# Attention and feed-forward block on eight cores: value loads issued ahead of value stores, a reordered first supertile, and six feed-forward tiles moved beside the last four attention chunks

### Which function is being tuned?

```python
x = L0_attn_x                                  # (4, 8192, 1024) float32
# attention: D_MODEL 1024, N_HEADS 16, D_LATENT 256, HEAD_DIM 64
q = (x @ Wq + bq).reshape(B, T, H, Dh)
kv = ((x @ Wdown + bdown) @ Wup + bup).reshape(B, T, H, 2 * Dh)
k, v = jnp.split(kv, 2, axis=-1)
att = jnp.einsum('bthd,btgd->bthg', q, k) / jnp.sqrt(jnp.float32(Dh))
att = jax.nn.softmax(att, axis=-1)
out = jnp.einsum('bthg,btgd->bthd', att, v).reshape(B, T, D)
x = _layernorm(x + out @ Wout + bout, axis=-1)
# feed-forward: HIDDEN 3072, int32 weights, scale 1/127
gate = jnp.einsum('bsd,hd->bsh', x, wg)
up = jnp.einsum('bsd,hd->bsh', x, wu)
h = jax.nn.silu(gate) * up
x = _layernorm(x + jnp.einsum('bsh,dh->bsd', h, wd), axis=-1)
```

### Which lines change?

1. V of chunk i is loaded at the start of SyncE's step i, ahead of that step's stores; before, V of chunk i - 1 was loaded in step i, behind the stores of step i - 1. The values of the next supertile are projected one chunk in each step, keys later.
2. The first supertile projects latent, keys and queries, and its scores follow; its values are projected beside chunk 0, into four buffers. Loads at the start are reordered (keys' weights ahead of queries', biases behind the first input, the second supertile's input at once).
3. Six gate and up tiles run beside chunks 28 to 31, and five, as before, in the tail behind chunk 31. The up weights load in three groups more before chunk 28, in the order MORD in which buffers come free; the hidden tiles h get other places (HOFF). ScalarE changes its function table back and forth for them.
4. VectorE's small operations are put in another order, and the product `rc2` is done on GpSimd.

```diff
...
-HPOS = ([16, 17, 18, 19] + [12, 13] + [20, 21, 22, 23] + [14, 15] + [8, 9, 10, 11] +
-        [0, 1, 2, 3] + [4, 5, 6, 7])
+MORD = [14, 15, 16, 17, 8, 9, 0, 1, 2, 3, 4, 5, 6, 7, 10, 11, 12, 13, 18, 19, 20, 21, 22, 23]
+HOFF = ([25792 + 512 * k for k in range(4)] + [20480, 20992] +
+        [512 * k for k in (16, 17, 18, 19, 12, 13, 20, 21, 22, 23, 14, 15, 8, 9, 10, 11, 0, 1)])
+EARLY = 6
...
-    ([("lat", 0, 0), ("lat", 1, 0)], [("q", 0, 0), ("k", 0, 0), ("k", 1, 0)]),
-    ([("q", 1, 0), ("v", 0, 0), ("v", 0, 1)], [("q", 2, 0), ("q", 3, 0)]),
-    ([("q", 4, 0), ("k", 2, 0), ("k", 3, 0)],
-     [("v", 1, 0), ("q", 5, 0), ("v", 1, 1), ("k", 4, 0), ("v", 2, 0)]),
-    ([("q", 6, 0), ("k", 5, 0), ("k", 6, 0)],
-     [("v", 2, 1), ("q", 7, 0), ("k", 7, 0), ("v", 3, 0), ("v", 3, 1)]),
+    ([("lat", 0, 0), ("lat", 1, 0)], [("q", 0, 0), ("v", 0, 0), ("v", 0, 1)]),
+    ([("q", 1, 0), ("v", 1, 0), ("v", 1, 1)], [("q", 2, 0), ("q", 3, 0)]),
+    ([("q", 4, 0), ("k", 0, 0), ("k", 1, 0)],
+     [("v", 2, 0), ("q", 5, 0), ("k", 2, 0), ("v", 2, 1), ("k", 3, 0)]),
+    ([("q", 6, 0), ("k", 4, 0), ("k", 5, 0)],
+     [("k", 6, 0), ("q", 7, 0), ("k", 7, 0), ("v", 3, 0), ("v", 3, 1)]),
 ]
-QTR = [first + then for first, then in HALVES]
-USES = [u for quarter in QTR for u in quarter]
-NU = len(USES)
-QBASE = [sum(len(x) for x in QTR[:k]) for k in range(4)]
-def on_act(kind, a):
-    return kind == "lat" or (kind == "q" and a != 3) or (kind == "k" and a >= 2)
-def on_dve(kind, a):
-    return not on_act(kind, a)
-ABEF = [sum(on_act(u[0], u[1]) for u in USES[:n]) for n in range(NU + 1)]
-VBEF = [sum(on_dve(u[0], u[1]) for u in USES[:n]) for n in range(NU + 1)]
-def a_through(n):
-    return (n // NU) * ABEF[NU] + ABEF[n % NU + 1]
-def v_through(n):
-    return (n // NU) * VBEF[NU] + VBEF[n % NU + 1]
-LAST_Q = max(n for n, u in enumerate(USES) if u[0] in "qk")
+HEADS = ([("lat", 0, 0), ("lat", 1, 0)] + [("k", a, 0) for a in range(8)] +
+         [("q", a, 0) for a in range(8)])
+VALUES = [("v", a, b) for a in range(4) for b in range(2)]
...
+def slots():
+    plan, n = {}, 0
+    for i in range(-1, NCH):
+        st = i // 4 + 1
+        first, then = [], []
+        if i == -1:
+            first = [(0,) + u for u in HEADS]
+        elif i == 0:
+            first = [(0,) + u for u in VALUES] + [(1,) + u for u in HALVES[0][0]]
+            then = [(1, "q", 0, 0)]
+        elif i == 1:
+            first = [(1, "q", 1, 0)] + [(1, "v", a, b) for a in range(2) for b in range(2)]
+            then = [(1,) + u for u in HALVES[1][1]]
+        elif st < NST:
+            first = [(st,) + u for u in HALVES[i % 4][0]]
+            then = [(st,) + u for u in HALVES[i % 4][1]]
+        k = len(first)
+        numbered = [(n + j,) + u for j, u in enumerate(first + then)]
+        plan[i] = numbered[:k], numbered[k:]
+        n += len(numbered)
+    return plan
...
+def on_act(st, kind, a):
+    if kind == "lat":
+        return True
+    if st == 0:
+        return kind != "v" and a % 2 == 0
+    return (kind == "q" and a != 3) or (kind == "k" and a not in (3, 6))
...
+XLAST = [max(u[0] for u in USES if u[1] == st and u[2] in ("lat", "q")) for st in range(NST)]
+LATENT = [max(u[0] for u in USES if u[1] == st and u[2] == "lat") for st in range(NST)]
+QKLAST = [max(u[0] for u in USES if u[1] == st and u[2] in ("q", "k")) for st in range(NST)]
...
-        h = sb("h", O0, 12288, BF16)
+        h = sb("h", O0, 27840, BF16)
...
-        r2 = [sb(f"r2_{i}", O0 + 36864 + 4096 * i, 1024, F32) for i in range(3)]
+        r2 = [sb(f"r2_{i}", O0 + o, 1024, F32) for i, o in enumerate((36864, 4096, 45056))]
...
+        def values_of(c):
+            return x1[c - 2] if c in (2, 3) else vtok[c % 2]
...
+                def first_latent():
+                    for c in range(8):
+                        if c % 2 == 0:
+                            pe.wait_ge(d_xp[c // 2], 16)
+                        for a in range(2):
+                            if c == 0:
+                                pe.wait_ge(d_wdl[a], 16)
+                            mm = pe.matmul(PR[a][:, :],
+                                           wdl[:, a * 1024 + c * 128:a * 1024 + (c + 1) * 128],
+                                           xT[0][:, c * 512:(c + 1) * 512],
+                                           start=(c == 0), stop=(c == 7))
+                            if c == 7:
+                                mm.then_inc(p_pr, 1)
...
+                beside = {NCH - 4: ([(gate, 0), (up, 0)], [(gate, 1)]),
+                          NCH - 3: ([(up, 1), (gate, 2)], [(up, 2)]),
+                          NCH - 2: ([(gate, 3), (up, 3)], [(gate, 4)]),
+                          NCH - 1: ([(up, 4), (gate, 5)], [(up, 5)])}
...
+                    first, then = PLAN[i]
+                    if i < 0:
+                        first_latent()
+                        first = first[2:]
+                    hidden_first, hidden_then = beside.get(i, ([], []))
                     for u in first:
                         project(*u)
+                    for product, n in hidden_first:
+                        product(n)
                     if i >= 2:
                         weigh_values(i - 2)
                     if i >= 3:
                         project_out(i - 3)
                     for u in then:
                         project(*u)
+                    for product, n in hidden_then:
+                        product(n)
                     if i >= 4:
                         turn(i - 4)
...
+                beside = {NCH - 4: ([], [0, 1]), NCH - 3: ([2], []), NCH - 2: ([3], [4]),
+                          NCH - 1: ([5], [])}
...
+                    first, then = PLAN[i]
+                    gates_first, gates_then = beside.get(i, ([], []))
                     if i >= 0:
                         pick_even(i)
                     for u in first:
-                        if on_act(u[2], u[3]):
+                        if on_act(*u[1:4]):
                             evict(*u)
+                    for n in gates_first:
+                        silu(n)
                     if i >= 2:
                         collect(i - 2)
                     if i >= 5:
                         turned(i - 5)
+                    if i > NCH - 4:
+                        act.preload_act_table_set(EXP_SET)
                     if i >= 0:
                         exps(i)
                     for u in then:
-                        if on_act(u[2], u[3]):
+                        if on_act(*u[1:4]):
                             evict(*u)
-                act.preload_act_table_set(SILU_SET)
+                    if i >= NCH - 4:
+                        act.preload_act_table_set(SILU_SET)
+                    for n in gates_then:
+                        silu(n)
...
+                        if c == 0 and b == 0:
+                            ve.wait_ge(d_bv, 16)
+                        if c >= 4 and b == 0:
+                            ve.wait_ge(d_vs[(c - 2) % 4], 128 * ((c - 2) // 4 + 1))
...
-                    ve.wait_ge(v_rc, c + 1)
-                    if c >= 1:
-                        ve.wait_ge(g_p, c)
-                    ve.tensor_tensor(rc2[:, :].rearrange("p (n e) -> p n e", e=2),
-                                     rc[:, :].unsqueeze(2).broadcast_to([128, 16, 2]),
-                                     par.unsqueeze(1).broadcast_to([128, 16, 2]),
-                                     ALU.mult).then_inc(v_r2c, 1)
...
+                    elif n == EARLY + 6:
+                        ve.wait_ge(p_av, NCH)
+                    elif n == EARLY + 12:
+                        ve.wait_ge(g_x1, NCH - 2)
+                    elif n == EARLY + 16:
+                        ve.wait_ge(g_x1, NCH - 1)
...
+                beside = {NCH - 4: ([], [0]), NCH - 3: ([1], [2]), NCH - 2: ([], [3]),
+                          NCH - 1: ([4], [5])}
...
+                    amid, last = beside.get(i, ([], []))
                     if i >= 1:
-                        sums(i - 1)
+                        total(i - 1)
                     if i >= 0:
-                        pick_odd(i)
-                    for u in early:
+                        pick_odd(i, 0)
+                    if i >= 1:
+                        inverse(i - 1)
+                    if i >= 0:
+                        for b in range(1, 4):
+                            pick_odd(i, b)
+                    for u in early[:1]:
+                        evict(*u)
+                    if i >= 0:
+                        largest(i)
+                    for u in early[1:]:
                         evict(*u)
                     if i >= 1:
                         turn(i - 1, 0)
                         turn(i - 1, 1)
+                    for n in amid:
+                        hidden(n)
...
+                def values_out(i):
+                    for n, st, kind, a, b in (PLAN[i][0] + PLAN[i][1] if i < NCH else []):
+                        if kind == "v" and b == 1:
```

(147 more changed lines are left out.)

161 lines of the change are left out of this document (74 added, 87 removed).

### What does the profiler show before the change?

The page is one execution under the profiler, slowest core; times in us unless marked ns, Lnnn a source line. Parts: engine busy times, 40 slices in busy tenths (PEclk is TensorE's granted clock), DMA queues, the critical chain, the costliest instruction groups (busy, mean ns, idle before and its releaser), DMA issues.

```text
span 1508.5 us, 26023 instructions; the slowest of 8 cores (1492.9 to 1508.5 us)
## 1 busy us (share of the span) xinstructions
PE 1395.1 (92%) x9216; PEld 708.6 (47%) x9216; DVE 557.9 (37%) x987; ACT 415.4 (28%) x770; POOL 281.7 (19%) x421
## 2 busy tenths in 40 slices
PE   4689898898966999999999999999999999999996
PEld 2456565565633444444444444444444444444443
DVE  1267786687775422212222222222221122222222
ACT  1355565566644211111111111111111201111110
POOL 2125554455555800000100000000010000000000
PEclk9899999999987999999999999999999999999998
DMA  9677878976659990200200110020030011011001
GB/s 145 107 145 162 175 135 173 176 135 145 156 126 183 172 196 27 77 1 15 98 1 1 56 56 1 36 78 0 15 98 1 1 68 45 0 45 40 1 22 63
DMA packets 112955, 119.71 MB, mean 79 GB/s; under 512 B 74688, under 2 KB 74688, under 8 KB 110656
## 3 DMA queue, kind: packets, MB, share of 16 engines
q1 hardware_dynamic: 98864, 84.99, 20.5%
q0 software_dynamic: 13968, 33.07, 15.1%
HBM read 109.14 MB, written 41.94 MB: 100 GB/s over the span
## 4 chain that ended last, share of the span: by engine, by line
PE 78%; DMA 7%; SPq 6%; DVE 4%; issue 3%; POOL 1%; ACT 0%; DVEq 0%; POOLq 0%; ACTq 0%
PE S L396 22%; PE PR L375 21%; PE PR L366 21%; PE S L336 6%; SPq L757 6%; PE PR L262 4%; DMA v_s<-vtok 2%; DMA V<-v_s 2%; DMA wupv<-wupv 2%; PE S L320 1%; DVE st L616 1%; DVE Sc L569 1%; PE PR L282 1%; DMA x1t_s<-x1t 1%; PE PR L274 1%
## 5 line engine op out<-in xcount | busy, mean ns | idle before, releaser
L375 PE MATMUL PR<-x1Tb,wu 128*128 128x512 bf16 x1536 | 362.8, 379 | 0.2 <-ACT sil L501 0.2
L366 PE MATMUL PR<-x1Tb,wg 128*128 128x512 bf16 x1536 | 362.9, 379 | 0.0
L396 PE MATMUL S<-wdn,h 128*128 128x512 bf16 x1536 | 332.8, 379 | 0.0
L675 DVE TENSOR_TENSOR h<-PR,sil 128x512 bf16<-128x512 f32 x192 | 132.8, 692 | 517.7 <-PE PR L375 512.6
L501 ACT ACTIVATE sil<-PR 128x512 bf16<-128x512 f32 x192 | 114.6, 597 | 572.1 <-PE PR L366 572.0
L375 PEld LDWEIGHTS PR<-x1Tb,wu 128*128 128x128 bf16 x1536 | 150.2, 98 | 181.7 <-issue 0.6
L396 PEld LDWEIGHTS S<-wdn,h 128*128 128x128 bf16 x1536 | 150.3, 98 | 181.2
L366 PEld LDWEIGHTS PR<-x1Tb,wg 128*128 128x128 bf16 x1536 | 150.2, 98 | 180.7
L927 POOL TENSOR_TENSOR vep<-mv,bias_sb 128x1 f32<-128x1 f32 x32 | 6.1, 192 | 932.9 <-DVE mv L719 932.9
L262 PE MATMUL PR<-xT,wq 128*64 128x256 bf16 x2048 | 125.0, 278 | 10.8 <-ACT Q L450 10.7
L707 DVE SCALAR_TENSOR_TENSOR r<-S,x1k 128x512 f32<-128x512 f32 x64 | 44.3, 692 | 231.5 <-PE S L396 231.5
(11 more groups left out here) (55 smaller groups left out, 819.9 us busy)
## 6 DMA issues: line engine op xcount, KB each, us to landing
xk<-x SPq DMA_DIRECT2D x32, 512.0 KB, 4.7
y<-r SPq DMA_DIRECT2D x32, 512.0 KB, 2.6
v_s<-vtok SPq DMA_DIRECT2D x256, 32.0 KB, 3.0
V<-v_s SPq DMA_DIRECT2D x32, 256.0 KB, 4.3
x_s<-x SPq DMA_DIRECT2D x32, 256.0 KB, 6.0
x1t_s<-x1t SPq DMA_DIRECT2D x32, 256.0 KB, 6.2
x1Tb<-x1t_s SPq DMA_DIRECT2D x8, 1024.0 KB, 6.9
x1k<-x_s SPq DMA_DIRECT2D x32, 256.0 KB, 2.7
```

The costliest lines, as they stand in the source:

```text
L366: mm = pe.matmul(PR[2 * n % 3][:, :], wg[:, m * 1024 + j * 128:m * 1024 + (j + 1) * 128], x[:, :, j, :], start=(j == 0), stop=(j == 7))
L375: mm = pe.matmul(PR[(2 * n + 1) % 3][:, :], wu[:, m * 1024 + j * 128:m * 1024 + (j + 1) * 128], x[:, :, j, :], start=(j == 0), stop=(j == 7))
L396: mm = pe.matmul(DB[n % 4], h[:, o:o + 128], wdn[:, k * 1024 + hf * 512:k * 1024 + (hf + 1) * 512], start=(j == 0), stop=(j == MT - 1))
L675: ve.tensor_tensor(h[:, o:o + 512], PR[(2 * n + 1) % 3][:, :], sil[n % 2][:, :], ALU.mult).then_inc(v_h, 1)
```

### What were the times without the change?

| what | before |
|---|---|
| median of 3 runs (lowest to highest) | 1519.52 us (1511.36 to 1520.79) |
| the profiled execution: time, span | 1510.05 us, 1508.5 us |
| PE (TensorE) busy, share of the span | 1395.1 us, 92% |
| DVE, ACT, POOL busy | 557.9, 415.4, 281.7 us |
| PE busy, 0 to 104 us (granted clock 0.90) | 64.3 us |
| PE busy, 104 to 432 us (0.97) | 294.0 us |
| PE busy, 432 to 490 us (0.79) | 32.4 us |
| PE busy, 585 to 1508.5 us (1.00) | 911.7 us |
| one store v_s<-vtok, from issue to landing (x256) | 3.0 us |
| one load V<-v_s, from issue to landing (x32) | 4.3 us |

### Faster or slower?

New time over old: 0.9648, so faster.

The kernel after takes 1467.55 us (median of 4 runs, 1456.79 to 1607.13) against 1517.49 us before; ratio 0.9648, 95% interval 0.9577 to 0.9720.

The account below looks back on a forecast made before the run. The prediction took TensorE, 92% busy, to bound the kernel. Its gains for start, steady run and last four chunks, 10 + 20 + 30 = 60 us, gave 1519.5 - 60 = 1459.5, say 1458 us, range 1438 to 1482.

Parts of the forecast that it names:

- The start: Up to the first weighted values: scores come some 20 us sooner, most of that waited away again; gain counted 10 us.
- the steady run: Chunks between the first weighted values and the last four: TensorE's 16.2 us of waits for V go; gain counted 20 us.
- TensorE sets the end, and the gain must come from the holes of the attention part: Whole kernel: TensorE is 92% busy, the feed-forward from its first down product nearly full; only attention holes can give time.
- The last four chunks: Chunks 28 to 31: one wait for V goes and gate and up tiles fill other holes; gain counted 30 us.
- the wait for V of 10.91 us: In chunks 28 to 31: one TensorE wait for V, 10.91 us, expected to go.
- The tiles' price, 20.7 us: Beside chunks 28 to 31: six gate and up tiles of about 3.45 us each take 20.7 us out of the feed-forward.
- the chunks are then full rather than shorter: Chunks 28 to 31: tiles fill the waits of about 4.60 us for VectorE's picking, without shortening the chunks.
- The table changes on ScalarE: In chunks 28 to 31: table changes and more load traffic may cost a few us.
- the 4 us added for it: Between start and last four chunks: first matmuls behind a long wait run at a lower clock; 4 us more gain.
- The way to the other side: Chain through ScalarE, VectorE and GpSimd lengthens about 4 us in each of 32 chunks: 1588 us; slower by over 1%, 0.03.

### Why was the prediction right, and where it was not?

The prediction, 1458 us with a range from 1438 to 1482, holds the measured 1467.55 us, and the forecast of faster is right. The main cause is that holes on TensorE in the attention part were closed or filled. In the steady stretch, from the first weighted values to the scores of chunk 28, TensorE's waits fell from 37.3 to 12.7 us (medians of the eight cores, as are the stretches and parts below), and its busy time by 7.8 us at a granted clock of 1.00 instead of 0.97. From there to the weighted values of chunk 31 the waits fell from 20.0 to 0.7 us, with six feed-forward tiles in their place. Undone or done one by one, the parts are: the six tiles 21.0 us, loads of V ahead of the stores 12.8 us, VectorE's small operations out of the way of the score picks 12.7 us, and rests that no run isolated of 6.7 us in the steady stretch and 5.2 us behind it. A longer start gave 9.7 us back.

The total came out nearer than its terms. The start was 19.7 us worse than counted and the steady run 12.2 us better; that these two partly cancel is luck.

- **"TensorE sets the end, and the gain must come from the holes of the attention part": right.** The feed-forward from its first down product on takes 923.6 us before and 923.7 us after. From the scores of chunk 28 the kernel is 26.2 us shorter, and with the tiles alone taken out of the chunks 21.0 us of that are lost again.
- **The last four chunks, counted at 30 us: 26.2 measured, near, but composed otherwise.** The term that was too large is the wait for V of 10.91 us. It was read on one core; three of the eight waited for V there, and the other five waited some 4.6 us for VectorE's picks in its place. With the V loads alone brought forward in the kernel before, this part gained 1.2 us. The tiles' price, 20.7 us, is close to the 21.0 us lost without them, though the way is another: with the tiles beside the chunks, TensorE needs 19.2 us less between the weighted values of chunk 31 and the first down product, and the chunks up to there are 4.5 us shorter as well. So "the chunks are then full rather than shorter" is half of it: they are also shorter, since without holes the granted clock is 1.00 instead of 0.83, and one output projection takes 3.63 us instead of up to 6.11. (Medians need not add up; besides, two cores of the kernel after took some 935 us for the feed-forward from its first down product on.) The table changes on ScalarE cost no wait on TensorE that the trace shows.
- **The steady run, counted at 20 us: 32.2 measured.** The step that failed is that all of it was put down to the V loads and the clock behind their waits, and the new order of VectorE's small operations was given no price. V brought forward alone, in the kernel before, gained 12.8 us: waits for V of 15.3 us went, but those for picked scores grew from 13.5 to 20.0 us. The clock counted as forecast, 5.3 us of busy time against the 4 us added for it. With V's order kept and VectorE's order and the product undone, 12.7 us were lost; with the product alone put back, 3.7. The picks free the PSUM tensor that weighted values are written to, so what stands ahead of them on VectorE is on TensorE's path. The other 6.7 us (344.3 less 312.1, 12.8 and 12.7) are half waits, 30.0 to 26.5 us, and half busy time, 301.2 to 298.1 us, as the granted clock rose from 0.99 to 1.00. The order of projections and evictions and the even spread of the stores are left as their cause; no run took these apart. In the kernel after, V's loads put back cost 9.5 us, less than the 12.8; there a step has 8 stores instead of up to 16, which may be the reason but was not tested.
- **The start, counted at a gain of 10 us: a loss of 9.7.** The prediction let the scores come some 20 us sooner and said that most of this lead would be waited away again, since the values of chunks 4 and 5 wait for the stores of chunks 2 and 3. The scores came 11.7 us sooner, and more than that was waited away. What it missed is that the output weights, 2 MB, and 1 MB of input behind them now load when chunk 1 is stored instead of chunk 3. On the slowest core one value store then takes 20.83 us to land and TensorE waits 18.45 us. With these loads held until chunk 3 is stored, the last store lands in 2.01 us, but GpSimd waits 60.1 us in place of 50.7, and the loads collide with the next values' stores: waits of 16.65 and 8.42 us, and the scores of chunk 28 no sooner. Loading the weights behind GpSimd's first subtraction, which would avoid the hold, was not tried; so what the start could give stays open.
- **The way to the other side, a chunk's chain longer by about 4 us through one GpSimd step more: it did not happen.** The steady stretch is shorter, and putting the product back from GpSimd on VectorE made it 3.7 us longer.

The medians hide one thing. The time is that of the slowest core, and waits for V differ by core: 11.3 to 20.2 us in the steady stretch before. In the executions compared, the slowest core ended 8.7 us behind the median core in the kernel before, 3.9 us with V's loads alone brought forward, and 11.8 us with V's loads alone put back in the kernel after (medians). So the order of the V loads is worth more in the measured time than in the stretches: brought forward alone it took 1.46%, some 22 us of 1517.49. This is probably part of why the stretches add up to 48.7 us while the ratio stands for 53.4 (0.0352 x 1517.49); besides, the profiled execution of before, at 1510.05 us, was shorter than its median, and that of after, at 1474.8 us, longer.

Two pages of the Trainium skill bear on this. "DMA: Bandwidth & Descriptors", section "Queues, rings and completion order", says that each DMA engine takes turns between the queues it has work for, a packet at a time. The trace agrees that queues share the engines: a store on SyncE's queue landed in 2.01 us with GpSimd's loads held back and in 20.83 us beside them. It does not show the turns: most stores issued beside these loads landed only about when the last load did, at 85.72 us. "ScalarE: Activation LUTs", section "What ACT_TABLE_LOAD costs", gives about 1283 ns for a table load and about 1380 ns of drain. The trace of ScalarE after, on core 6, agrees with the first and shows no such drain:

```profile
442.86 1.02 ACT L543 ACTIVATE x1t<-X 128x1024 bf16<-128x1024 bf16 x1
443.90 1.28 ACT L581 ACT_TABLE_LOAD   x1
445.20 0.42 ACT L524 ACTIVATE Eb<-Sm 128x256 bf16<-128x256 f32 x1
445.63 1.28 ACT L588 ACT_TABLE_LOAD   x1
```

Two changes with an exponential between them took 3.01 us in a chunk of 10.45 us.

### What carries over to other kernels?

When a wait is taken from a loop, look for the wait that ended just before it: part of what an earlier load gains can turn into waiting for the next engine (here 6.5 of 15.3 us), and short operations that stand ahead of the one that frees a buffer are worth moving, here 12.7 us for some half a microsecond in each chunk. Read a wait on all cores before it is priced: the 10.91 us here was one core's, and taking away waits that differ by core also brings the slowest core nearer to the others. Holes that dependencies force can be filled with work from elsewhere, which paid twice here, where the holes also lowered the clock: 19.2 us of work moved and 4.5 us of shorter chunks. When stores and bulk loads get new release points, check which transfers then run side by side, and what else stands behind the wait in the program of the engine that issues them.

### What did the runs show of the hardware?

Behind the same long wait the granted clock differed from core to core, in one execution. In the profiled execution of the kernel after, TensorE waited on core 0 and on core 6 for 17.53 and 18.45 us, and both had a granted clock of 0.50, the lower of its two levels (1.2 GHz), from 66 to 88 us. From 120 to 140 us, with TensorE busy nearly throughout, core 0 first, then core 6:

```profile
120.00:140.00 20.00, 19.15 (x262) 13.74 (x261) 16.90 (x33) 10.20 (x22) 10.21 (x14) 1.00 0.75 166
```

```profile
120.00:140.00 20.00, 19.97 (x170) 10.90 (x168) 14.36 (x29) 10.89 (x22) 11.46 (x17) 0.81 0.59 133
```

Core 0 is back at full clock (2.4 GHz); core 6, and core 7 with it, stay at 0.81 up to 220 us. The steady stretch took 327.1 us on core 6 against 312.1 on core 0, and core 6 was the slowest. It is not a trait of the kernel: its mean clock over the whole span was 0.964 on core 6 here, and no core was below 0.982 in the executions of 1456.79 and 1460.31 us. What holds the clock there was not found.
